# A decoder layer's cross-attention: three PSUM banks for scores and two for maxima, in place of two and three

## What was changed

Bank 2 goes from the ring of the maxima to the ring of the scores. The rings are now banks 0 and 1 for maxima and banks 2, 4 and 5 for scores. `pe_max` then waits for the maximum two before it instead of three, and `pe_score` for the exponential three before it instead of two; it also runs three scores ahead of the tile's own instead of two. Since the ring of the last group (4, 5, 3, 6) now differs in length, its first four scores wait for all exponentials of the groups before.

```diff
-MAX_BANKS = 3
-SCORE_BANKS = [4, 5]
+MAX_BANKS = 2
+SCORE_BANKS = [2, 4, 5]
...
             if n >= LAST_SCORES + len(LAST_BANKS):
                 pe.wait_ge(S["s_exp"], n - len(LAST_BANKS) + 1)
-            elif len(SCORE_BANKS) <= n < LAST_SCORES + len(SCORE_BANKS):
+            elif n >= LAST_SCORES:
+                pe.wait_ge(S["s_exp"], LAST_SCORES)
+            elif n >= len(SCORE_BANKS):
                 pe.wait_ge(S["s_exp"], n - len(SCORE_BANKS) + 1)
```

## What the kernel has to compute

```python
x = _layernorm(x + _L0_xattn_ref(ctx_1024, x, ctx_1024, mask, Wq, Wk, Wv, Wo, bo))

q = (query @ Wq.T).reshape(b, q_len, h, hd)      # 4 x 512 x 16 x 16
k = (key @ Wk.T).reshape(b, k_len, h, hd)        # 4 x 1601 x 16 x 16
v = (value @ Wv.T).reshape(b, k_len, h, hd)
product = jnp.einsum('bqhd,bkhd->bhqk', q, k)
product = jnp.where(mask == 0, jnp.float32(-1e+20), product)
scores = jax.nn.softmax(product / jnp.sqrt(hd), axis=-1)
out = jnp.einsum('bhqk,bkhd->bqhd', scores, v).reshape(b, q_len, h * hd)
return out @ Wo.T + bo
```

## The kernel as it stood

| | before |
|---|---|
| median of 3 | 1492.91 us (1492.11 to 1498.88) |
| profiled execution | 1488.96 us |
| its span | 1487.2 us |
| PE busy | 1232.5 us (83%) |
| DVE (VectorE) busy | 920.0 us (62%) |
| ACT (ScalarE) busy | 785.8 us (53%) |
| PE / DVE / ACT busy in 400 to 500 us | 93.8 / 80.0 / 64.8 us |
| PE / DVE / ACT busy in 500 to 600 us | 95.1 / 69.9 / 63.2 us |

### Profiler output for the unedited kernel

The page is one execution under the profiler, slowest core; times in us unless marked ns, Lnnn a source line. Parts: engine busy times, 40 slices in busy tenths (PEclk is TensorE's granted clock), DMA queues, the critical chain, the costliest instruction groups (busy, mean ns, idle before and its releaser), DMA issues. The chain is left out here.

```text
span 1487.2 us, 22577 instructions
## 1 busy us (share of the span) xinstructions
PE 1232.5 (83%) x6687; PEld 633.3 (43%) x6688; DVE 920.0 (62%) x3619; ACT 785.8 (53%) x1497; POOL 500.2 (34%) x429
## 2 busy tenths in 40 slices
PE   3548799999999999999999997798791889999933
PEld 1331243344333334333332341223470778888822
DVE  2308578776788776787778879970610445555447
ACT  1351456666666665666667654568230456666500
POOL 2522203130123210123210000277762467777720
PEclk9875799999999999999999997899795999999957
DMA  7598105233216503215502110144898997777475
GB/s 270 165 301 228 43 1 133 78 113 88 70 56 155 143 17 89 67 51 154 152 4 76 45 41 18 38 154 159 301 387 306 367 366 242 228 237 232 139 292 225
DMA packets 141625, 231.54 MB, mean 156 GB/s; under 512 B 22826, under 2 KB 121269, under 8 KB 139456
## 3 DMA queue, kind: packets, MB, share of 16 engines
q1 hardware_dynamic: 119472, 172.66, 37.5%
q0 software_dynamic: 17408, 42.00, 7.6%
q10 hardware_dynamic: 4624, 15.41, 3.1%
HBM read 143.00 MB, written 95.37 MB: 160 GB/s over the span
## 5 line engine op out<-in xcount | busy, mean ns | idle before, releaser
L1123 ACT ACTIVATE probs<-ps 128x512 f32<-128x512 f32 (+1 forms) x832 | 471.9, 602 | 275.7 <-PE ps L906 273.8
L859 PE MATMUL ps<-k_flat,q_aug 96*128 96x401 bf16 (+1 forms) x1024 | 333.2, 353 | 53.0 <-DVE mx L868 30.1
L868 DVE CUSTOM_DVE_ANT_0 ps<-ps,spare 128x401 f32<-128x401 f32 (+1 forms) x512 | 280.0, 604 | 128.3 <-PE ps L859 126.3
L906 PE MATMUL ps<-q_aug,k_flat 99*128 99x512 bf16 (+1 forms) x832 | 315.2, 389 | 38.1 <-ACT probs L1123 14.1
L868 DVE CUSTOM_DVE_ANT_0 ps<-ps,bias 128x401 f32<-128x401 f32 (+1 forms) x512 | 279.8, 604 | 85.7 <-PE ps L859 84.8
L859 PEld LDWEIGHTS ps<-k_flat,q_aug 96*128 96x128 bf16 x1024 | 100.8, 99 | 336.8 <-DVE mx L868 231.4
L1600 POOL DMA_INDIRECT y_dram<-qk,goals x192 | 190.7, 993 | 102.9 <-ACT qk L1575 58.2
L919 PE MATMUL ps<-probs,v_aug 128*17 128x512 f32 (+1 forms) x1664 | 223.3, 609 | 0.9 <-ACT probs L1123 0.5
L906 PEld LDWEIGHTS ps<-q_aug,k_flat 99*128 99x128 bf16 (+1 forms) x832 | 81.9, 100 | 174.2 <-ACT probs L1123 107.3
L868 DVE DVE_READ_ACCUMULATOR2_ANT mx<- 128x1 f32 x1024 | 143.9, 140 | 0.0
L1575 ACT ACTIVATE qk<-ps,weight 128x256 f32<-128x256 f32 x192 | 82.1, 470 | 107.5 <-PE ps L1482 89.5
(11 more groups left out here) (257 smaller groups left out, 1409.1 us busy)
## 6 DMA issues: line engine op xcount, KB each, us to landing
arena<-xs_dram SPq DMA_DIRECT2D x192, 192.0 KB
k_flat<-k_dram SPq DMA_DIRECT2D x16, 1200.8 KB, 8.5
w_flat<-y_dram SPq DMA_DIRECT2D x4, 4096.0 KB, 25.9
arena<-in_mask SPq DMA_DIRECT2D x16, 800.5 KB, 4.8
xs_dram<-no_row SPq DMA_DIRECT2D x64, 192.0 KB, 4.2
k_dram<-parts SPq DMA_DIRECT2D x24, 384.0 KB, 4.3
w_flat<-in_up_w SPq DMA_DIRECT2D x34, 256.0 KB, 7.9
w_flat<-in_down_w SPq DMA_DIRECT2D x17, 512.0 KB, 8.0
```

Of the source, the lines that this page charges most:

```text
L859: nc.tensor.matmul(ps[:, n % MAX_BANKS, 0:w], q_aug[0:ROWS, group % SLOTS, j, t * P:(t + 1) * P], k_aug[0:ROWS, group % SLOTS, j, c0:c0 + ...
L868: nc.vector.tensor_tensor_reduce(out=ps[:, n % MAX_BANKS, 0:w], in0=ps[:, n % MAX_BANKS, 0:w], in1=bias[z % 2][:, t, c0:c0 + w], scale=1.0 ...
L906: last = nc.tensor.matmul(ps[0:w, bk, :], k_aug[:, group % SLOTS, j, k * P:k * P + w], q_aug[:, group % SLOTS, j, :], start=not masked, st ...
L1123: nc.scalar.activation(probs[0:KW[k], n % PRING, :], ps[0:KW[k], score_bank(n), :], ACT.Exp, scale=HD ** -0.5).then_inc(S["s_exp"], 1)
```

## Expected

The prediction took the attention stage to be bound by hand-offs between three engines around an in-order TensorE. About 60 us lost less 20 us recovered gave net about +40 us, so 1530 us, range 1496 to 1568.

## Measured

The kernel now needs 5.8% more time.

The kernel with two banks for maxima and three for scores takes 1583.17 us (median of 4, 1581.44 to 1584.60) against 1495.89 us for the kernel before in the same session: a ratio of 1.058, 95% interval 1.055 to 1.062, 87 us slower. It lies above the range of 1496 to 1568 us. The profiled executions have spans of 1582.8 and 1487.2 us.

A forecast was written before the change was run, and what follows sets the result against it.

The forecast's parts named there:

- TensorE's queue is in order and the hand-offs set the pace: Attention stage, about 240 to 900 us: no engine is full; whichever matmul has no free bank holds up everything behind it.
- A tile with a side product loses the wait of its second maximum: In the tile at 646 us, the second maximum waits for VectorE until about 647.40 instead of 646.80, delaying the product 0.6 us.
- Some 150 of 208 tiles at 0.4 us, 60 us: Attention tiles with side products, some 150 of 208, lose 0.4 us each to the missing maxima bank, about 60 us.
- The third score bank returns 20 us: Attention stage: of some 30 us of unhidden score waits for ScalarE, a third score bank recovers two thirds, 20 us.
- Other stages do not change: Outside the attention stage, the other stages of the kernel keep their times.

## Review

### Why the prediction had the direction right and the size wrong

**The cause.** A maximum here is the matmul of one chunk of the row maxima, which VectorE then reduces. Two banks are too few for the maxima, because a maximum without a bank stands in TensorE's queue in front of everything else. With the maxima cut to two banks and the freed bank left idle, the kernel took 1590.76 us against 1492.82: 98 us. The third score bank returned 8 to 11 of them (1583.17 us with it). The idle time of TensorE's matmul side that VectorE ended, in front of the maxima, grew from 30.1 to 106.7 us in the two traces, whose spans are 95.6 us apart (the medians 87).

**"TensorE's queue is in order and the hand-offs set the pace": right.** From 400 to 500 us TensorE, VectorE and ScalarE were busy for 93.8, 80.0 and 64.8 us in the kernel before, TensorE's records with the latency of its pipeline in them; who holds whom decided. The sharpest test: with one maximum of a tile issued behind the side product instead of in front of it, same banks, same work, the kernel went from 1583 to 1535 us. The same move with three banks gained only 8 us.

**"A tile with a side product loses the wait of its second maximum": right as a mechanism.** The prediction read from one tile that the maximum would wait 0.6 us and hold the product. In a tile of the same kind in the changed kernel TensorE stood idle for 0.55 us before the maximum, and the product came 0.72 us later than with the bank free (its maximum started 0.89 us behind the one before it, of which 0.17 us is the matmul's own pace). With the maximum moved behind it, the product followed its predecessor by 0.17 us instead of 1.06.

**"Some 150 of 208 tiles at 0.4 us, 60 us": the step that failed, a term that was mis-sized.** The prediction let the maxima's lost bank cost 60 us, all of it in tiles with a side product. It measured 98 us, with the bank taken from the maxima and left idle. By the schedule 138 tiles have a side product, not 150, and 102 of them a pair of maxima in front of it; when pairs at the end of a tile were parted, 48 us came back, 0.47 us for each of the 102, so the price per tile was about right. What was left out is every other place where a maximum can be held. In the second quarter of a tile, after VectorE had starved for 1.69 us, the third of three maxima that wanted to start within 0.6 us was still held for 0.51 us, since a bank comes back only 1.08 us after its maximum was issued; putting other work of TensorE in front of such maxima too, in 38 more pairs, brought another 9 us. The twelfth group, which starts a side product in only 2 of its 13 tiles, grew from 44.7 to 50.5 us. Tiles with 6 to 8 maxima have pairs in two quarters or more: the first group, with the most of them, grew by 12.8 us, where the other fourteen with maxima beside them grew by 5.1 on average (70.9 / 14). And the 64 maxima ahead of all scores took 41.1 us to VectorE's next step instead of 35.5, a term that was not thought of.

**"The third score bank returns 20 us": about twice too high.** It returned 8 to 11 us, and 10 us with the pair parted. The prediction took the waits of the scores' weight loads for ScalarE as they stood in 500 us of the kernel before (51.4 us), carried them over to a stage of 660 us, took half as hidden and two thirds of the rest as won. That half and those two thirds no run shows, and the groups run for longer than 660 us: over the whole span the waits are 107.3 us. But these waits are not independent of the others: with the maxima at two banks and the scores unchanged at two, they had already fallen to 73.6 us; that TensorE came to the scores later and found ScalarE done is the likely reason. The third score bank took them only from there to 61.2 us.

**"Other stages do not change": right for what follows, not for what comes before.** The last group, which has no maxima beside it, took 25.2 us in both kernels, and the expert stage behind it 1 us more. But from the first maximum to the first exponential 8.2 us were added in the traces, 5.6 of them in the 64 maxima just named.

The sum was therefore 60 less 20 where it should have been 98 less 8 to 11: both errors had the same sign. The first comes from pricing one kind of place, the second from pricing one wait by the totals of the kernel before as if the others stood still.

By the ratios to the kernel before, the loss of 5.8% fell to 2.8% with the last pair parted in the 102 tiles and to 2.2% with 38 more pairs parted; these two parts, some 45 and 9 us, are shown by runs. That the remaining 2.2%, 33 us, are held maxima too (99 pairs still back to back, and maxima behind a score that find both banks full) is only argued from the traces. The share of the 64 maxima ahead of the scores stays open: lending them the third bank moved the median by 4 us, with times that spread over 8.

The Trainium skill, "Perfetto Trace Analysis", section Matmuls, advises that independent matmul groups rotate through PSUM banks so that the evacuation of one overlaps the matmuls of the next. This case agrees: with the maxima rotating through two banks instead of three and nothing else changed, the kernel took 1590.76 us against 1492.82.

### What to carry to other kernels

Before moving a buffer from one ring to another, ask for each ring what the producer does when it is empty: with an in-order queue the price is everything that stands behind the blocked instruction, not the blocked work. Count a ring by the time from issue to reuse (1.08 us here) against how close its users stand in the queue (here three of them within 0.6 us), in every place of the schedule, not in the typical tile. If the ring can't grow, put other work of the producer between two of its users: one maximum moved behind a side product, in 102 tiles, was worth 48 us here with two banks, and still 8 us with three.

### What the runs showed that was not expected

Two banks slow a run of maxima at the lower clock, and hardly at the higher one. Ahead of the scores, TensorE's granted clock is 0.50 (1.2 GHz). The timeline after, 150 to 153 us, two maxima to a row:

```profile
150.07 1.04 PE L859 MATMUL ps<-k_flat,q_aug 96*128 96x401 bf16 x2 [0.20 <-DVE mx L868]
151.32 1.05 PE L859 MATMUL ps<-k_flat,q_aug 96*128 96x401 bf16 x2 [0.21 <-DVE mx L868]
152.58 1.04 PE L859 MATMUL ps<-k_flat,q_aug 96*128 96x401 bf16 x2 [0.21 <-DVE mx L868]
```

A pair comes every 1.25 us, 0.63 us a maximum, where the kernel before has 3.71 us for 7, 0.53 us each. That is VectorE's own pace: its reductions start there at 124.49, 125.02 and 125.55 us. At a clock of 1.00 (2.4 GHz), in the kernel with two banks and a tile's last maximum behind the side product, three maxima with scores between them start at 250.87, 251.40 and 251.95, 0.53 to 0.55 us apart, with two banks too. The matmul takes 0.34 us there instead of 0.52. An estimate from these numbers: a bank comes back after 1.08 us at the higher clock, two maxima at 0.54 us each, which is VectorE's pace, and after 1.25 us at the lower one. One short stretch at the higher clock is thin evidence; no run varied the clock alone.

The engine whose bank was taken and the engine that fills it waited longer for each other at the same time, 106.7 against 30.1 us on one side and 297.0 against 211.1 us on the other. Here that pair of growing waits came with blocking by order. That a plain shift of the bottleneck would lengthen one and shorten the other is what I would expect, but no run here shows it.
